# A third x strip, and the order of VectorE's work in the block products

**Profile.** How to read it: one execution, slowest core, us unless ns; L and a number is a source line. 1 busy time by engine, 2 the same in 40 slices (tenths; PEclk the granted TensorE clock), 3 DMA queues, 4 the chain that set the end, 5 groups by cost and what they waited for, 6 DMA issues and landing times.

```text
span 3376.3 us, 80553 instructions; the slowest of 8 cores (3347.3 to 3376.3 us)
## 1 busy us (share of the span) xinstructions
PE 3151.7 (93%) x28416; PEld 2185.8 (65%) x28416; DVE 2048.0 (61%) x3905; ACT 970.8 (29%) x1986; POOL 563.3 (17%) x805
## 2 busy tenths in 40 slices
PE   5999999999999999999999999999799987798886
PEld 5975656566565665656656576565358876687775
DVE  4755565555656565555655555555577675766666
ACT  3733233333333333232333333332221211112111
POOL 2212212222222222222122200012000001000000
PEclk8999999999999999999999999999899998899998
DMA  9678989988998879988989878679884657555555
GB/s 247 198 111 149 139 145 151 152 151 134 153 153 150 142 144 148 153 149 142 145 154 148 144 120 126 103 151 212 179 173 140 201 178 223 187 180 185 189 178 159
DMA packets 874662, 539.11 MB, mean 160 GB/s; under 512 B 675616, under 2 KB 743200, under 8 KB 874272
## 3 DMA queue, kind: packets, MB, share of 16 engines
q1 hardware_dynamic: 794656, 336.79, 50.6%
q0 software_dynamic: 72704, 184.59, 26.4%
q10 hardware_dynamic: 6912, 12.59, 1.5%
HBM read 324.04 MB, written 83.89 MB: 121 GB/s over the span
## 4 chain that ended last, share of the span: by engine, by line
PE 73%; DMA 12%; DVE 8%; issue 4%; SPq 2%; ACT 1%; DVEq 0%; POOL 0%; ACTq 0%; POOLq 0%
PE pj_ps L725 31%; PE pj_ps L721 12%; PE s_ps L753 7%; PE o_ps L774 7%; PE s_ps L831 5%; DMA pt_big<-p_big 4%; PE pj_ps L831 4%; DMA out<-xst 3%; DMA ast<-s_at 2%; DVE ngm L1092 2%; PE pj_ps L730 2%; PE o_ps L831 2%; DMA W<-wqkv 1%; PE o_ps L690 1%; PE pj_ps L690 1%
## 5 line engine op out<-in xcount | busy, mean ns | idle before, releaser
L725 PE MATMUL pj_ps<-xT,W 128*128 128x512 bf16 x5760 | 1301.8, 379 | 0.0
L725 PEld LDWEIGHTS pj_ps<-xT,W 128*128 128x128 bf16 x5760 | 559.5, 98 | 639.1
L1092 DVE TENSOR_REDUCE ngm<-s_ps 128x1 f32<-128x128 f32 (+15 forms) x512 | 661.2, 1291 | 54.2 <-DVE s_ps L1090 2.2
L1116 DVE SCALAR_TENSOR_TENSOR at_st<-o_ps,rcp,bvt 128x128 f32<-128x128 f32 x512 | 179.0, 350 | 585.7 <-PE o_ps L774 575.7
L926 ACT ACTIVATE p_big<-s_ps,ngm 128x1024 bf16<-128x1024 f32 (+7 forms) x256 | 189.7, 741 | 1148.4 <-DVE ngm L1092 1133.6
L721 PEld LDWEIGHTS pj_ps<-W,xT 128*128 128x128 bf16 x7680 | 437.5, 98 | 19.8
L721 PE MATMUL pj_ps<-W,xT 128*128 128x128 bf16 x7680 | 448.4, 219 | 0.0
L919 ACT ACTIVATE p_sm<-s_ps,ngm 128x128 bf16<-128x128 f32 (+7 forms) x256 | 189.7, 741 | 417.2 <-DVE ngm L1092 412.8
L753 PE MATMUL s_ps<-kT,qT 128*128 128x512 bf16 (+3 forms) x1200 | 299.4, 347 | 10.3 <-ACT p_big L926 10.2
L508 POOL DMA_DIRECT2D W<-wqkv x256 | 139.9, 552 | 934.2 <-PE s_ps L753 919.9
L932 ACT ACTIVATE p_big<-s_ps,ngm 128x1024 bf16<-128x1024 f32 x256 | 283.3, 1107 | 37.5 <-DMA pt_big<-p_big 37.3
(11 more groups left out here) (115 smaller groups left out, 3137.2 us busy)
## 6 DMA issues: line engine op xcount, KB each, us to landing
W<-wqkv POOLq DMA_DIRECT2D x256, 256.0 KB, 4.9
bs<-wf POOLq DMA_DIRECT2D x112, 512.0 KB, 5.1
x_pc<-x SPq DMA_DIRECT2D x64, 512.0 KB, 9.2
s_at<-at_st SPq DMA_DIRECT2D x512, 64.0 KB, 3.7
xp<-x POOLq DMA_DIRECT2D x128, 256.0 KB, 3.9
xst<-x SPq DMA_DIRECT2D x104, 256.0 KB, 3.1
ast<-s_at SPq DMA_DIRECT2D x104, 256.0 KB, 4.0
out<-xst SPq DMA_DIRECT2D x104, 256.0 KB, 3.9
```

Of the source, the lines that this page charges most:

```text
L725: ins = pe.matmul(ps[:], W[:, w, k, :], xT[:, 4 * tc:4 * tc + 4, k, :], start=(k == 0), stop=(k == NK - 1))
L1092: v.reduce_max(ngm[:, n % 4:n % 4 + 1], s_ps[:, base:base + nl], AXX, negate=True).then_inc(mx_done, 1)
L1116: v.scalar_tensor_tensor(at_st[n % 3][:], o_ps[n % 2][:, 0:128], rcp[:, n % 4:n % 4 + 1], bvt[g % 2][:], ALU.mult, ALU.add).then_inc(o_don ...
```

**Old kernel.**

| what | value |
|---|---|
| time, median of 3 runs | 3374.06 us (3368.73 to 3378.32) |
| the profiled execution: time, span | 3377.84 us, 3376.3 us |
| busy: TensorE / VectorE / ScalarE | 3151.7 (93%) / 2048.0 (61%) / 970.8 us (29%) |
| from 2560.20 to the end at 3376.3 | 816.10 us, TensorE busy 677.67, VectorE 542.23 |
| 10 ordinary rounds (2 to 4, 7 to 13), each from one V sum to the next | 56.20, 56.30, 58.10, 56.90, 58.80, 57.30, 60.20, 57.40, 57.10, 58.50 us |
| VectorE waiting for an attention strip, before L1203 | 191.6 us, 41 times |
| TensorE waiting for VectorE's L1179 / L1325 | 12.8 us, once / 11.0 us, 4 times |
| attention strip, from issue to landing | 4.0 us (median), 256 KB |

**Reference program.**

```python
xn = _layernorm(x)                                  # x: (8, 2048, 4096) float32
q = xn @ Wq.T + bq;  k = xn @ Wk.T + bk;  v = xn @ Wv.T + bv   # 32 query heads, 16 key heads, 128 each
w = softmax(where(causal, q @ k.T / sqrt(32), -inf))
attn = w @ v
s = max(abs(xn), axis=-1) / 127
xi = clip(round(xn / s), -128, 127)                 # int8
y = (xi @ w_int8.T) * matmul_out_scale              # int32 sum, scaled, to float16
out = x + attn + y * weight_scale * float16(s)
```

**Change tried.** x strips get a third buffer, and x and attention strips semaphores of their own. The load of an x strip waits for the store of three tiles before, that of an attention strip for the addition of two tiles before. Two loads of the second half's blocks get one semaphore per block. A table `FINS` says how many output additions stand at each of seven places of a round, and the order of VectorE's other work in a round is new; round 6 has two additions, round 7 has thirteen. The first additions of the last eight tiles move ahead of the last round's folds.

```diff
@@ -45,6 +45,15 @@
 N_R = len(ROUNDS)
 FIRST_G1 = NB - 2
 N_OUT = N_CONV + 8 * N_R
+
+FINS = [(0,) * 7, (2, 1, 1, 1, 1, 0, 1)] + [(3, 1, 1, 1, 1, 0, 1)] * (FIRST_G1 - 2)
+FINS += [(1, 0, 0, 1, 0, 0, 0), (5, 2, 1, 2, 1, 0, 2), (3, 1, 1, 2, 1, 0, 1)]
+FINS += [(3, 1, 1, 1, 1, 0, 1)] * (N_R - FIRST_G1 - 4) + [(3, 2, 1, 2, 1, 0, 0)]
+
+
+def fins_of(r, s):
+    n = N_CONV + sum(map(sum, FINS[:r])) + sum(FINS[r][:s])
+    return range(n, n + FINS[r][s])
 
 
 def b_slots():
@@ -212,7 +221,8 @@
     al = [at(f"al{i}", [128, 512], F32, tail_at[i] + 2048) for i in range(8)]
     ws_row = [at("ws_row0", [128, 512], F32, A2 + 24576), at("ws_row1", [128, 512], F32, A4 + 6144)]
     y16 = at("y16", [128, 512], FP16, A4 + 4096)
-    xst = [at(f"xst{i}", [128, 512], F32, A4 + 8192 + 2048 * i) for i in range(2)]
+    xst_at = (A4 + 8192, A4 + 10240, A4 + 3584)
+    xst = [at(f"xst{i}", [128, 512], F32, xst_at[i]) for i in range(3)]
     ast = [at(f"ast{i}", [128, 512], F32, A4 + 12288 + 2048 * i) for i in range(2)]
 
     with ExitStack() as es:
@@ -275,8 +285,8 @@
         xq_ld = [semaphore(f"xq_ld{i}") for i in range(8)]
         a22_ld = semaphore("a22_ld")
         a12_ld = semaphore("a12_ld")
-        a11_ld = semaphore("a11_ld")
-        a21_ld = semaphore("a21_ld")
+        a11_ld = [semaphore(f"a11_ld{i}") for i in range(4)]
+        a21_ld = [semaphore(f"a21_ld{i}") for i in range(4)]
         s1_done = semaphore("s1")
         s2_done = semaphore("s2")
         s5_done = semaphore("s5")
@@ -302,8 +312,9 @@
         p5_done = semaphore("p5")
         p6_done = semaphore("p6")
         y8_done = semaphore("y8")
-        st2_ld = [semaphore(f"st2_ld{i}") for i in range(2)]
-        out2_st = [semaphore(f"out2_st{i}") for i in range(2)]
+        xs_ld = [semaphore(f"xs_ld{i}") for i in range(3)]
+        as_ld = [semaphore(f"as_ld{i}") for i in range(2)]
+        out2_st = [semaphore(f"out2_st{i}") for i in range(3)]
         tl_ld = [semaphore(f"tl_ld{i}") for i in range(8)]
         tl_st = semaphore("tl_st")
         ws_ld = [semaphore(f"ws_ld{i}") for i in range(2)]
...
@@ -427,19 +438,27 @@
                 nb, tt = out_tile(f)
                 return slice(tt * 128, (tt + 1) * 128), slice(nb * 512, (nb + 1) * 512)
 
-            def load_strips(f):
+            def load_x(f):
                 rs_, cs_ = rows(f)
-                if f < N_CONV + 2:
-                    sp.wait_ge(out_st[f % 2], 16 * (N_CONV // 2))
+                k = f - N_CONV
+                if k < 2:
+                    sp.wait_ge(out_st[k], 16 * (N_CONV // 2))
+                elif k == 2:
+                    sp.wait_ge(r_done, N_CONV)
                 else:
-                    sp.wait_ge(out2_st[f % 2], 16 * ((f - N_CONV) // 2))
-                sp.dma_start(out=xst[f % 2][:], in_=x[rs_, cs_]).then_inc(st2_ld[f % 2], 16)
-                sp.dma_start(out=ast[f % 2][:], in_=s_at[rs_, cs_]).then_inc(st2_ld[f % 2], 16)
+                    sp.wait_ge(out2_st[k % 3], 16 * (k // 3))
+                sp.dma_start(out=xst[k % 3][:], in_=x[rs_, cs_]).then_inc(xs_ld[k % 3], 16)
+
+            def load_a(f):
+                rs_, cs_ = rows(f)
+                sp.wait_ge(r_done, f - 1)
+                sp.dma_start(out=ast[f % 2][:], in_=s_at[rs_, cs_]).then_inc(as_ld[f % 2], 16)
 
             def store_out(f):
                 rs_, cs_ = rows(f)
+                k = f - N_CONV
                 sp.wait_ge(r_done, f + 1)
-                sp.dma_start(out=out[rs_, cs_], in_=xst[f % 2][:]).then_inc(out2_st[f % 2], 16)
+                sp.dma_start(out=out[rs_, cs_], in_=xst[k % 3][:]).then_inc(out2_st[k % 3], 16)
 
             def load_tail(i):
                 rs_, cs_ = rows(N_OUT - 8 + i)
...
@@ -479,12 +498,14 @@
                     load_ws(1)
             for j in range(3):
                 sp.wait_ge(at_sto[j], at_ready(N_ITEMS - 1, j))
+            load_ws(N_CONV // 8)
             for f in range(N_CONV, N_OUT - 8):
-                load_strips(f)
-                if f % 8 == 0:
-                    load_ws(f // 8)
+                load_x(f)
+                load_a(f)
                 if f > N_CONV:
                     store_out(f - 1)
+                if f % 8 == 3:
+                    load_ws(f // 8 + 1)
                 if f == N_OUT - 13:
                     for i in range(4):
                         load_tail(i)
@@ -493,12 +514,11 @@
                     load_tail(5)
             load_tail(6)
             load_tail(7)
-            load_ws(N_OUT // 8 - 1)
             store_out(N_OUT - 9)
             for i in range(8):
                 store_tail(i)
-            sp.wait_ge(out2_st[0], 16 * ((N_OUT - 8 - N_CONV) // 2))
-            sp.wait_ge(out2_st[1], 16 * ((N_OUT - 8 - N_CONV) // 2))
+            for j in range(3):
+                sp.wait_ge(out2_st[j], 16 * ((N_OUT - 8 - N_CONV + 2 - j) // 3))
             sp.wait_ge(tl_st, 16 * 8)
 
 
@@ -637,7 +657,7 @@
                     gp.wait_ge(d3_done, r)
                     if r == FIRST_G1:
                         for p in range(4):
-                            load_a(p, 1, 0, a21_ld)
+                            load_a(p, 1, 0, a21_ld[p])
                     if r + 1 < N_R:
                         load_b(r + 1, "X", 0, 0, bx_ld)
                         load_b(r + 1, "Y", 1, 1, by_ld)
@@ -653,9 +673,9 @@
                         gp.wait_ge(un_done, u + 16)
                         for p in range(4):
                             load_a(p, 0, 1, a12_ld)
-                        gp.wait_ge(un_done, u + 20)
                         for p in range(4):
-                            load_a(p, 0, 0, a11_ld)
+                            gp.wait_ge(un_done, u + 17 + p)
+                            load_a(p, 0, 0, a11_ld[p])
                     gp.wait_ge(t6v_done, r + 1)
                     load_b(r + 1, "V", 0, 1, bv2_ld)
 
@@ -873,9 +893,9 @@
                     unit_product(r, p, bank_a[p], a_right(2 * p), "U")
 
                 pe.wait_ge(d3_done, r + 1)
-                if r == FIRST_G1:
-                    pe.wait_ge(a11_ld, 64)
                 for p in range(4):
+                    if r == FIRST_G1:
+                        pe.wait_ge(a11_ld[p], 16)
                     pe.wait_ge(p2_done, 4 * r + p + 1)
                     unit_product(r, p, bank_b[p], a_left(2 * p), "V")
 
@@ -1193,22 +1213,20 @@
                 v.tensor_tensor(flat(a_left(2 * p + 1)), flat(a_left(2 * p + 1)), flat(a_left(2 * p)),
                                  ALU.subtract).then_inc(s6_done, 1)
 
-            def add_strips(f):
-                i = (f - N_CONV) % 8
-                if f >= N_OUT - 8:
-                    v.wait_ge(tl_ld[i], 32)
-                    v.tensor_tensor(xl[i][:], xl[i][:], al[i][:], ALU.add).then_inc(xa_done, 1)
-                    return
-                v.wait_ge(st2_ld[f % 2], 32 * ((f - N_CONV) // 2 + 1))
-                v.tensor_tensor(xst[f % 2][:], xst[f % 2][:], ast[f % 2][:], ALU.add).then_inc(xa_done, 1)
-
-            def add_out(r, i):
-                f = N_CONV + 8 * r + i
+            def add_tail(i):
+                v.wait_ge(tl_ld[i], 32)
+                v.tensor_tensor(xl[i][:], xl[i][:], al[i][:], ALU.add).then_inc(xa_done, 1)
+
+            def add_out(f):
+                k = f - N_CONV
+                r, i = k // 8, k % 8
                 tt = out_tile(f)[1]
                 last = r == N_R - 1
-                xs_, as_ = (xl[i], al[i]) if last else (xst[f % 2], ast[f % 2])
+                xs_, as_ = (xl[i], al[i]) if last else (xst[k % 3], ast[f % 2])
                 if not last:
-                    add_strips(f)
+                    v.wait_ge(xs_ld[k % 3], 16 * (k // 3 + 1))
+                    v.wait_ge(as_ld[f % 2], 16 * (k // 2 + 1))
+                    v.tensor_tensor(xs_[:], xs_[:], as_[:], ALU.add).then_inc(xa_done, 1)
                 if i == 0:
                     v.wait_ge(ws_ld[ws_of(f)], 16 * ws_use(f))
                 v.wait_ge(y8_done, 8 * r + i + 1)
@@ -1217,6 +1235,21 @@
                                        ALU.mult, ALU.mult).then_inc(f_done, 1)
                 v.wait_ge(f_done, f + 1)
                 v.tensor_tensor(xs_[:], xs_[:], as_[:], ALU.add).then_inc(r_done, 1)
+
+            def fins(r, s):
+                for f in fins_of(r, s - 1):
+                    add_out(f)
+
+            def t7u(r):
+                v.wait_ge(un_done, 28 * r + 4)
+                v.wait_ge(z_done, r + 1)
+                v.wait_ge(d4_done, r + 1)
+                v.tensor_tensor(b_flat(r, "U"), b_flat(r, "U"), b_flat(r, "Z"), ALU.add).then_inc(t7u_done, 1)
+
+            def t6v(r):
+                v.wait_ge(un_done, 28 * r + 20)
+                v.wait_ge(d3_done, r + 1)
+                v.tensor_tensor(b_flat(r, "V"), b_flat(r, "V"), b_flat(r, "Z"), ALU.add).then_inc(t6v_done, 1)
 
             def fold_p1(r, p):
                 v.wait_ge(c4_done, 4 * r + p + 1)
@@ -1309,89 +1342,92 @@
                 last = r == N_R - 1
 
```

(111 more changed lines are left out.)

**Outcome.** New time over old: 0.9738, so faster.

The kernel after took 3290.95 us in the median of its runs (lowest 3271.46), the kernel before 3371.39 us in the median of its own. The ratio is 0.9738, 95% interval 0.97 to 0.9776: about 88 us faster. Runs with one die at a lower clock, as one of the changed kernel at 3675.99 us, are left out of this ratio and of all that follow. The profiled execution took 3271.46 us (span 3269.9 us, slowest core 1), 106 us less than the profiled one before; it was the fastest of its kernel, so the trace shows somewhat more than the ratio.

A forecast was written before the change was run, and what follows sets the result against it. TensorE was taken as the limit from round 0 of the block products on. Ordinary rounds 70 us, round before and group change 40, less about 6 given back, last stretch 12: together 116 us, giving 3258 us, range 3235 to 3295.

The forecast's parts named there:

- the one forecast: In the block products, TensorE loses time to one stop per round, waiting for a V sum that VectorE makes late.
- One stop per round, paid twice: Before each round's last four chains: 5.32 us of idle, then two chains at 5.41 us instead of 3.66, at lower clock.
- ordinary rounds: Ten rounds of block products without a special case: from 57.7 us to about 50.7 each, 70 us in all.
- What makes the V sum late: In VectorE's order: two additions waiting for strips, then Z sum, folds and U difference, all ahead of the V sum.
- The round before the group change: Round 5, from V sum to V sum: 73.40 us was to fall to 54.
- the last stretch: From the last V sum to the end, 36.10 us: loses a strip wait and eight tail additions before the last folds, 12 us.
- The group change: Round 6, 78.80 us with 61.24 of VectorE work: was to fall to 58, since most additions leave it.
- The 6 us: In the round after the group change: the time that the postponed additions were to give back.
- the way to end slower: Bursts of additions at round starts starve for strips, delaying second U sum and V difference: about 3400 us; slower given 0.03.

**Why the prediction was right, and where its sum was off.**

The forecast was 3258 us, range 3235 to 3295. Measured was a median of 3290.95 us, near the upper end, a ratio of 0.9738 and so about 88 us saved where 116 were forecast; the profiled execution, the fastest of its kernel, saved 106 us. The cause was the one forecast; that the median stayed in the range, by 4 us, is partly luck, as one round fell by more than its step gave and others by less.

**The main cause.** In the kernel before, the load of each x strip waited until the store of two tiles earlier had landed, and the load of the attention strip stood behind it in the queue: SyncE's queue waited 387.4 us for stores, 42.0 us after the change. With the new load rules and the third x buffer alone, VectorE's order untouched, the kernel took 0.9777 of the time before, about 75 of the 88 us. With the wait for the store put back for the attention strips only, it took 0.9898: that wait by itself costs some 41 us of the 75. VectorE's additions had stood waiting for strips (191.6 us, 104.9 after), and everything behind them in its order, above all the sum that TensorE's last four chains of a round need, came late.

The Trainium skill, "Perfetto Trace Analysis", section "Optimization Strategy", says that the same gap repeating on the engine that should be saturated can mean too few buffers for the next tile. This trace agrees: 13 stops before the last four chains of a round, and with a third buffer and freed loads that wait fell from 89.5 to 44.7 us, and to 7.3 us with VectorE's new order as well.

**One stop per round, paid twice: right.** The forecast had TensorE stop once a round for the V sum, the sum that its last four chains read; the idle was 5.32 us in the round read, and the next two chains took 5.41 us instead of 3.66. Eight ordinary rounds fell by 57.5 us, 7.2 us each, where 7.0 were forecast, to 50.5 us on average. Without a stop TensorE takes 48.91 us for the 448 matmuls of a round, at clock 1.00. The V sum was forecast to be ready 37 us into a round and needed at 42; in the rounds 2 to 4 it ended 38.4 to 39.8 us after TensorE began the round. That the second part is real is seen in TensorE's busy time: 20.1 us less for the same matmuls of rounds 1 to 13. The Trainium skill, "TensorE: Matmul & The Clock Gate", section "What's actually happening", has two clocks, 1.2 and 2.4 GHz, and the lower one after idleness. The trace agrees that stops cost clock: 1.00 in rounds without one, 0.87 in round 7 with its stop of 14.75 us.

**What makes the V sum late: both named, their shares not.** The forecast blamed the late strips and the work placed ahead of the V sum together. With VectorE's new order but two x buffers, so that the x loads wait for stores as before, the kernel took 0.9925 of the time, and the kernel before with the V sum alone moved ahead of four folds and the U difference 0.9922: some 25 us each. In both the stop moved, in whole or in part, to the second U sum of the round (52.4 and 31.9 us of waiting, 11.0 before). On top of the loads the rest of the change (the new order and the semaphores per block, not run apart) is worth about 13 us, and since the intervals of 0.9738 and 0.9777 overlap, even that is not sharp. The stops of about 2 us that the loads alone leave in most ordinary rounds are gone with it, but for one of 2.82 us in round 8.

**The round before the group change and the last stretch: right.** They fell by 18.6 us (19 forecast) and 12.0 us (12 forecast). Part of the second was moved and not saved: some additions of the last stretch now stand in the last round, which came out longer than forecast (below).

**The group change: the step that failed.** The forecast took most additions out of round 6, the group change, 78.80 us to 58, and had them give back about 6 us in round 7. Round 6 did fall, even to 52.39 us. But round 7 took 63.27 us from V sum to V sum where 50.7 + 6 was forecast, and 66.2 us by TensorE's own 448 matmuls, with a stop of 14.75 us in the profiled core and of 13.7 to 17.4 us in all eight. The 6 us had no term for the waits of the thirteen additions for their strips. Two attention strips are buffered, so from the third on each addition waits for a load that starts only when the addition two before is done. That a burst starves for strips and holds up the second U sum behind it is what the forecast had named as the way to end slower; it happened in this round. VectorE's timeline shows it; L1229 is the first step of an addition, L1247 the second U sum:

```profile
2877.07 0.69 DVE L1229 TENSOR_TENSOR xst<-xst,ast 128x512 f32<-128x512 f32 x1
...
2879.33 0.69 DVE L1229 TENSOR_TENSOR xst<-xst,ast 128x512 f32<-128x512 f32 x1
...
2886.74 0.69 DVE L1229 TENSOR_TENSOR xst<-xst,ast 128x512 f32<-128x512 f32 x1 [5.08 <-DMA ast<-s_at]
...
2890.56 0.69 DVE L1229 TENSOR_TENSOR xst<-xst,ast 128x512 f32<-128x512 f32 x1 [1.48 <-DMA ast<-s_at]
...
2895.44 0.69 DVE L1229 TENSOR_TENSOR xst<-xst,ast 128x512 f32<-128x512 f32 x1 [2.54 <-DMA ast<-s_at]
...
2898.86 0.69 DVE L1229 TENSOR_TENSOR xst<-xst,ast 128x512 f32<-128x512 f32 x1 [1.08 <-DMA ast<-s_at]
...
2901.88 0.69 DVE L1229 TENSOR_TENSOR xst<-xst,ast 128x512 f32<-128x512 f32 x1 [0.68 <-DMA ast<-s_at]
...
2904.14 2.29 DVE L1247 TENSOR_TENSOR bs<-bs,bs 128x4096 bf16<-128x4096 bf16 x1
```

Five additions take 17.4 us (2886.74 to 2904.14), 3.5 us each, where one without a wait takes 2.26 us (2877.07 to 2879.33). Two more stand ahead of them, and 5.08 us of waiting for the third's strip, so the second U sum starts at 2904.14 us. TensorE had begun the round at about 2876.5 (its stop ends at 2905.28 and lasted 14.75 us, and two groups of 7.0 us come before it) and could have used that sum 21 us later, at 2897.5. The five waits are 10.9 us; without them, by estimate, the sum would have ended at 2895.6, in time (ScalarE's copy, reckoned the same way, 3.9 us late). No run gave the attention strips a third buffer. TensorE's row named ScalarE, which waits for the same additions, as the releaser. With ScalarE freed of them the kernel took 0.9723 of the time before, no different from 0.9738; the stop was 14.72 us on the profiled core and only stood at the second U sum (11.6 to 14.7 us on the eight cores). And with the additions spread evenly again, the stop stood in round 6, at 16.64 us, and the ratio was 0.971, again no different. Keeping additions out of the group change bought nothing here.

**The last round: mis-sized as well.** It was counted among the ordinary ones at 50.7 us and took 61.93. It has nine additions and four of the last tiles' first additions ahead of its V sum, and SyncE issues eight tail loads, 3211.31 to 3216.60 us, ahead of the pair of strips that the addition at 3224.23 us waits 4.96 us for. The timeline of SyncE's queue (L466 and L467 are tail loads, L450 and L455 the pair):

```profile
3211.31 0.40 SPq L466 DMA_DIRECT2D xl<-x  x1
...
3215.53 1.07 SPq L467 DMA_DIRECT2D al<-s_at  x1
3216.69 1.57 SPq L450 DMA_DIRECT2D xst<-x  x1
3218.35 0.58 SPq L455 DMA_DIRECT2D ast<-s_at  x1
```

and VectorE's timeline:

```profile
3224.23 0.69 DVE L1229 TENSOR_TENSOR xst<-xst,ast 128x512 f32<-128x512 f32 x1 [4.96 <-DMA ast<-s_at]
```

TensorE then stops for 4.15 us at a fold and 4.49 us at the V sum. This is read from the trace; no run moved the tail loads or the additions. The last round and the stretch behind it together fell by 8.6 us (58.50 + 36.10 to 61.93 + 24.07), where 19.8 were forecast. Rounds 7 and 13 are 6.6 + 11.2 = 17.8 us longer than forecast; round 6, at 5.6 us less than forecast, makes up for some of it.

**Left open.** The runs of the changed kernel behind its ratio lie between 3271 and 3291 us. The profile is of the fastest, and what the slowest core does in the others was not seen.

**What to carry to other kernels.**

When an engine is late at the same place of every round, look at the queue that feeds it: a load that waits for a store of the same buffer has a whole store and a whole load in each of its cycles, and a further buffer, with the other operand's load tied to its own last reader, took most of that out here (387.4 us of waiting for stores to 51.6 us with the loads alone). A new order on an engine that starves moves the stop to the next thing that TensorE needs; give it its data first, then order it. Work postponed in a burst can be limited by how many of its inputs are buffered (3.5 us an addition here, 2.26 us without a wait), so price a burst by the loads too, not by the engine's time alone.

**What the runs showed of the hardware that was not expected.**

What a stop costs in clock isn't told by its length alone: the next two chains took 3.65 us after idle times of 1.94 and 2.60 us with the loads alone, and 3.65 us after 3.27 us but 5.32 us after 3.01 us with the wait for the store put back. A single strip takes little longer to land although this part of the work now takes 107 us less for the same bytes, with 218 and 219 GB/s in rounds 2 and 3, where they had 202 and 187 before: the median from issue to landing is 4.6 us for the attention load (4.0 before), 4.1 us for the x load (3.1 before) and 3.2 us for the store (3.9 before). The timelines of TensorE with the loads alone and with the wait put back:

```profile
3060.12 3.65 PE L842 MATMUL pj_ps<-bs,xT 128*128 128x256 bf16 x32 [2.60 <-DVE bs L1379]
```

```profile
2728.87 3.65 PE L846 MATMUL pj_ps<-bs,xT 128*128 128x256 bf16 x32 [3.27 <-DVE bs L1383]
...
3200.33 5.32 PE L846 MATMUL pj_ps<-bs,xT 128*128 128x256 bf16 x32 [3.01 <-DVE bs L1383]
```
